# Moving the token transpose to slot 14, two batches ahead, and the bf16 split of q and k to GpSimd

### What does this kernel compute?

```python
mod = (_silu(c) @ wmod).reshape(8, 6, 1, -1)          # sa, ca, ga, sb, cb, gb
h = _layernorm(x) * (1 + ca) + sa
qkv = einsum('bnc,ce->bne', h, w_qkv)                 # q, k, v to 16 heads of 8
attn = softmax(einsum('bhnd,bhmd->bhnm', q, k) / sqrt(128))
x = x + ga * (einsum('bhnm,bhmd->bhnd', attn, v) merged @ w_out)
h = _layernorm(x) * (1 + cb) + sb
x = x + gb * moe(h)     # softmax router, top 2 of 8, silu(h @ w_gate) * (h @ w_up) @ w_down
```

### Which lines change?

A function `schedule(b)` takes the place of the table. The token transpose xT moves from slot 0, for batch b+1, to slot 14, for batch b+2 (batch 1's stays in slot 0 of the first round), and GpSimd's normalisation for it moves behind that of the second layer norm. For batches 1 to 7 ScalarE makes one float32 copy of q (and k) from PSUM in q_rest (k_rest), and GpSimd makes high, middle and low from it: cast, subtraction in place, cast, subtraction. VectorE's subtraction and ScalarE's middle cast are gone there. Batch 0 is as before.

```diff
-    TASKS = {
-        (0, 0): "xT", (0, 2): "max1", (1, 0): "q", (2, 0): "k", (3, 0): "o0", (4, 0): "o1", (4, 2): "max2",
-        (5, 0): "attnT", (6, 0): "proj", (8, 0): "v", (8, 2): "max3", (10, 0): "x1T", (11, 0): "router",
-        (12, 1): "max0", (15, 0): "combT",
-    }
+    def schedule(b):
+        plan = {(0, 2): ("max1", b), (4, 2): ("max2", b), (8, 2): ("max3", b), (12, 1): ("max0", b + 1),
+                (3, 0): ("o0", b - 1), (4, 0): ("o1", b - 1), (5, 0): ("attnT", b - 1), (6, 0): ("proj", b - 1),
+                (8, 0): ("v", b + 1), (10, 0): ("x1T", b - 1), (11, 0): ("router", b - 1), (14, 0): ("xT", b + 2),
+                (15, 0): ("combT", b - 1)}
+        if b == 0:
+            plan.update({(0, 0): ("xT", 1), (1, 0): ("q", 1), (2, 0): ("k", 1)})
+        else:
+            plan.update({(1, 0): ("q", b + 1), (2, 0): ("k", b + 1)})
+        return {at: task for at, task in sorted(plan.items()) if 0 <= task[1] < B}
...
+            def split(b, n, rest, high, middle, low):
+                pool.wait_ge(s[f"{n}_rest_ready"], b + 1)
+                pool.wait_ge(s[f"{n}_stored"], 16 * STORES * b)
+                pool.sem_inc(s["waited"])
+                nc.gpsimd.tensor_copy(high, rest[:]).then_inc(s[f"{n}_high"], 1)
+                pool.wait_ge(s[f"{n}_high"], b + 1)
+                nc.gpsimd.tensor_tensor(rest[:], rest[:], high, ALU.subtract).then_inc(s[f"{n}_step"], 1)
+                pool.wait_ge(s[f"{n}_step"], b)
+                pool.sem_inc(s["waited"])
+                nc.gpsimd.tensor_copy(middle, rest[:]).then_inc(s[f"{n}_mid"], 1)
+                low_part(b, low, rest, middle, f"{n}_mid", f"{n}_split")
...
             def body(b, par, first, last):        # GpSimd
-                if not last:
-                    normalise1(b + 1)
+                if first:
+                    normalise1(1)
                 split_max(b, 1)
                 if last:
                     split_weights(0)
                 else:
-                    low_q(b + 1)
+                    split_q(b + 1)
                 if not last:
-                    low_k(b + 1)
+                    split_k(b + 1)
                 split_max(b, 2)
...
                     normalise2(b - 1)
+                if b + 2 < B:
+                    normalise1(b + 2)
...
                 elif name == "q":                 # ScalarE; k likewise
                     act.wait_ge(s["misc_full"], use + 1)
                     if not (isinstance(b, int) and b == 0):
-                        act.wait_ge(s["q_stored"], 16 * STORES * b)
-                    nc.scalar.activation(q_parts[:, Q_HIGH, :], misc_f, ACT.Copy).then_inc(s["q_high"], 1)
+                        act.wait_ge(s["q_split"], b)
+                        nc.scalar.activation(q_rest[:], misc_f, ACT.Copy).then_inc(s["q_rest_ready"], 1)
+                    else:
+                        nc.scalar.activation(q_parts[:, Q_HIGH, :], misc_f, ACT.Copy).then_inc(s["q_high"], 1)
...
-                        if at == MIDDLE_Q and not last:
-                            middle_part(b + 1, q_parts[:, Q_MID, :], q_rest, "q_rest_ready", "q_mid")
-                        if at == MIDDLE_K and not last:
-                            middle_part(b + 1, k_parts[:, K_MID, :], k_rest, "k_rest_ready", "k_mid")
...
-                            if (t, j) in REST and not last:        # VectorE, (1, 2): q, (2, 2): k
-                                evacuate(None, b + 1, 1 - par, REST[t, j])
```

More of the change, by code:

```diff
@@ L50, in adaln_block, with misc_use @@
     LOADS = 2
-    TASKS = {
-        (0, 0): "xT", (0, 2): "max1", (1, 0): "q", (2, 0): "k", (3, 0): "o0", (4, 0): "o1", (4, 2): "max2",
-        (5, 0): "attnT", (6, 0): "proj", (8, 0): "v", (8, 2): "max3", (10, 0): "x1T", (11, 0): "router",
-        (12, 1): "max0", (15, 0): "combT",
-    }
+    def schedule(b):
[8 more added lines that the diff above has]
+        return {at: task for at, task in sorted(plan.items()) if 0 <= task[1] < B}
     PROJECT = ("xT", "q", "k", "v")
-    NEXT = PROJECT + ("max0",)
     OUTPUT = ("o0", "o1", "attnT", "proj", "x1T", "router", "combT")
[L63 to L82, removed]
+    BEFORE = PROJECT + ("max0",)
+    TURNS = [(b, at) for b in range(B) for at in schedule(b)]
+    def misc_use(b, at):
+        return len(BEFORE) + TURNS.index((b, at))
     def tail_use(n):
-        return len(BEFORE) + len(tasks(True, False)) + (B - 2) * len(tasks(False, False)) \
-            + len(tasks(False, True)) + n
+        return len(BEFORE) + len(TURNS) + n
     TAIL = OUTPUT
@@ L258, in adaln_block @@
             ln1_bn ln1_mv ln1_step ln1_ready ln1_scaled xn_ready
-            hT_ready q_high k_high q_rest_ready k_rest_ready q_mid k_mid q_split k_split v_ready
+            hT_ready q_high k_high q_rest_ready k_rest_ready q_mid k_mid q_split k_split q_step k_step v_ready
             q_stored k_stored stacked_first stacked
@@ L551, in low_k, with split_q, split_k @@
                 low_part(b, k_parts[:, K_LOW, :], k_rest, k_parts[:, K_MID, :], "k_mid", "k_split")
+            def split(b, n, rest, high, middle, low):
[9 more added lines that the diff above has]
+                low_part(b, low, rest, middle, f"{n}_mid", f"{n}_split")
+            def split_q(b):
+                split(b, "q", q_rest, q_parts[:, Q_HIGH, :], q_parts[:, Q_MID, :], q_parts[:, Q_LOW, :])
+            def split_k(b):
+                split(b, "k", k_rest, k_parts[:, K_HIGH, :], k_parts[:, K_MID, :], k_parts[:, K_LOW, :])
             pool.wait_ge(s["half_ready"], 1)
@@ L679, in evacuate @@
                     if not (isinstance(b, int) and b == 0):
-                        act.wait_ge(s["k_stored"], 16 * STORES * b)
-                    nc.scalar.activation(k_parts[:, K_HIGH, :], k_bank(b), ACT.Copy).then_inc(s["k_high"], 1)
+                        act.wait_ge(s["k_split"], b)
+                        nc.scalar.activation(k_rest[:], k_bank(b), ACT.Copy).then_inc(s["k_rest_ready"], 1)
+                    else:
+                        nc.scalar.activation(k_parts[:, K_HIGH, :], k_bank(b), ACT.Copy).then_inc(s["k_high"], 1)
                 elif name == "v":
@@ L729, in _ @@
                     middle_part(0, k_parts[:, K_MID, :], k_rest, "k_rest_ready", "k_mid")
-                evacuate(misc_use(0, None, None, name), 0, 0, name)
+                evacuate(BEFORE.index(name), 0, 0, name)
                 if name.startswith("max"):
@@ L733, in _ @@
                     place_max(0, 0, int(name[3:]))
-            MIDDLE_Q, MIDDLE_K, ROUTER_EXP = (2, 0), (3, 0), (12, 0)
+            ROUTER_EXP = (12, 0)
             STORE_MAX = {(1, 0): 1, (5, 0): 2, (9, 0): 3, (13, 0): 0}
@@ L770, in body @@
                             evacuate(None, b - 1, 1 - par, "router")
[L771 to L774, removed]
+                        name, of = schedule(b).get(at, (None, None))
+                        if name not in (None, "router") and not (last and name in ("x1T", "combT")):
+                            evacuate(misc_use(b, at), of, of % 2, name)
             over_batches(act, body)
@@ L855, in evacuate @@
                 if name == "q":
-                    dve.wait_ge(s["q_high"], b + 1)
-                    if not (isinstance(b, int) and b == 0):
-                        dve.wait_ge(s["q_split"], b)
+                    dve.wait_ge(s["q_high"], 1)
                     nc.vector.tensor_tensor(q_rest[:], misc_f, q_parts[:, Q_HIGH, :], ALU.subtract).then_inc(s["q_rest_ready"], 1)
                 elif name == "k":
-                    dve.wait_ge(s["k_high"], b + 1)
-                    if not (isinstance(b, int) and b == 0):
-                        dve.wait_ge(s["k_split"], b)
+                    dve.wait_ge(s["k_high"], 1)
                     nc.vector.tensor_tensor(k_rest[:], k_bank(b), k_parts[:, K_HIGH, :], ALU.subtract).then_inc(s["k_rest_ready"], 1)
@@ L984, in _ @@
                     row_max(0, 0, t, j)
-            REST = {(1, 2): "q", (2, 2): "k"}
+            LN2_STATS = {(6, 1): (0, 1), (7, 0): (2, 3), (7, 1): (4,)}
             SPLIT_DOWN, FIRST_BLOCK = (11, 0), (14, 1)
-            LN2_STATS = {(6, 1): (0, 1), (7, 0): (2, 3), (7, 1): (4,)}
             ROUTE = {(12, 1): softmax_sum, (13, 0): sort, (13, 1): pick, (14, 0): denominator}
@@ L1007, in body @@
                                 ROUTE[at](b - 1)
-                        name = TASKS.get(at)
+                        name, of = schedule(b).get(at, (None, None))
                         if last and half == 0 and t >= DRAIN and t % (SHARE * CH) == 1:
@@ L1015, in body @@
                         if last and name in ("x1T", "combT"):
[L1016 to L1019, removed]
+                            drain_task(misc_use(b, at), b - 1, name)
+                        if name not in (None, "q", "k"):
+                            evacuate(misc_use(b, at), of, of % 2, name)
             dve.wait_ge(s["top_const"], 1)
@@ L1237, in _ @@
             pe.wait_ge(s["mod_ready"], 3)
```

(10 more changed lines are left out.)

### What does the profiler show before the change?

How to read it: one execution, slowest core, us unless ns; L and a number is a source line. 1 busy time by engine, 2 the same in 40 slices (tenths; PEclk the granted TensorE clock), 3 DMA queues, 4 the chain that set the end, 5 groups by cost and what they waited for, 6 DMA issues and landing times.

```text
span 652.8 us, 10459 instructions
## 1 busy us (share of the span) xinstructions
PE 601.1 (92%) x3349; PEld 277.6 (43%) x3349; DVE 548.4 (84%) x1039; ACT 440.2 (67%) x837; POOL 267.9 (41%) x384
## 2 busy tenths in 40 slices
PE   4299999999999999999999999897999999999995
PEld 3112222332322322322322322236777777777773
DVE  3698889999999999999999999528788888888884
ACT  1207878879788788888878878774655555555552
POOL 4431112222222222222222212436576776776763
PEclk9757999999999999999999999999899999999998
DMA  7712703403404303404304401173244445444401
GB/s 190 174 64 52 223 4 87 144 19 84 148 20 97 135 20 92 141 20 98 133 21 99 133 20 47 47 204 104 98 131 153 132 135 154 134 132 152 136 19 33
DMA packets 49094, 65.77 MB, mean 101 GB/s; under 512 B 9544, under 2 KB 30544, under 8 KB 49040
## 3 DMA queue, kind: packets, MB, share of 16 engines
q1 hardware_dynamic: 46416, 64.32, 34.1%
q10 hardware_dynamic: 2624, 0.79, 0.5%
HBM read 47.26 MB, written 17.83 MB: 100 GB/s over the span
## 4 chain that ended last, share of the span: by engine, by line
PE 47%; DVE 20%; POOL 15%; ACT 8%; issue 7%; DMA 1%; SPq 1%; POOLq 0%; DVEq 0%; ACTq 0%
PE o_acc L1198 16%; PE s_row L1171 14%; POOL hid_lo L601 11%; DVE negmax L850 8%; DVE probs L1060 7%; PE s_col L1184 7%; ACT probs L645 3%; ACT hid_hi L786 3%; POOL h_lo L607 2%; PE misc L1136 1%; PE misc L1152 1%; PE misc L1122 1%; PE misc L1119 1%; DVE probs L1050 1%; SPq L306 1%
## 5 line engine op out<-in xcount | busy, mean ns | idle before, releaser
L850 DVE TENSOR_REDUCE negmax<-s_row 128x1 f32<-128x512 f32 x512 | 321.7, 682 | 32.1 <-PE s_row L1171 30.7
L645 ACT ACTIVATE probs<-s_col 128x512 f32<-128x512 f32 x512 | 273.3, 598 | 67.1 <-PE s_col L1184 64.1
L1171 PE MATMUL s_row<-k_stack,q_stack 64*128 64x512 bf16 x512 | 140.8, 402 | 23.2 <-DMA k_stack<-k_scr 10.9
L601 POOL TENSOR_TENSOR hid_lo<-probs,hid_hi 128x512 fp32r<-128x512 f32 x87 | 128.8, 1497 | 62.5 <-ACT hid_hi L786 62.5
L1198 PE MATMUL o_acc<-probs,v_aug 128*32 128x512 f32 x1024 | 136.4, 605 | 0.0
L1184 PE MATMUL s_col<-q_stack,k_stack 64*128 64x512 bf16 x512 | 127.4, 380 | 3.3 <-ACT probs L645 2.7
L786 ACT ACTIVATE hid_hi<-probs 128x512 fp32r<-128x512 f32 x88 | 55.7, 633 | 85.7 <-DVE probs L1060 85.7
L1171 PEld LDWEIGHTS s_row<-k_stack,q_stack 64*128 64x128 bf16 x512 | 35.4, 93 | 176.9 <-DVE negmax L850 133.7
L1060 DVE TENSOR_TENSOR probs<-probs,q_stack 128x512 f32<-128x512 f32 x56 | 61.9, 1106 | 15.4 <-POOL hid_lo L601 14.3
L509 POOL CAST negmax_parts<-negmax 128x16 bf16<-128x16 f32 x32 | 6.3, 198 | 166.1 <-DVE negmax L850 166.1
L1050 DVE TENSOR_TENSOR probs<-probs,s_col 128x512 f32<-128x512 f32 x88 | 59.5, 677 | 2.9 <-ACT probs L806 1.6
(11 more groups left out here) (138 smaller groups left out, 684.0 us busy)
## 6 DMA issues: line engine op xcount, KB each, us to landing
q_scr<-q_parts SPq DMA_DIRECT2D x48, 128.0 KB, 2.4
k_scr<-k_parts SPq DMA_DIRECT2D x48, 128.0 KB, 2.4
q_stack<-q_scr SPq DMA_DIRECT2D x8, 768.0 KB, 6.5
k_stack<-k_scr SPq DMA_DIRECT2D x8, 768.0 KB, 7.8
q_stack<-combT_scr SPq DMA_DIRECT2D x24, 256.0 KB, 3.4
k_stack<-combT_scr SPq DMA_DIRECT2D x16, 224.0 KB, 3.0
q_stack<-combT_scr SPq DMA_DIRECT2D x16, 192.0 KB, 2.8
q_stack<-combT_scr SPq DMA_DIRECT2D x16, 160.0 KB, 2.5
```

The costliest lines, as they stand in the source:

```text
L601: nc.gpsimd.tensor_tensor(hid_lo[k % HIDDEN][:], weighed[(par + k) % 2], hid_hi[k % HIDDEN][:], ALU.subtract).then_inc(s["hid_split"], 1)
L645: nc.scalar.activation(probs[t % 2][:, j, :], s_col[score_bank("col", u)][:], ACT.Exp, scale=INV_SCALE).then_inc(s["exp_done"], 1)
L850: nc.vector.tensor_reduce(negmax[n % 2][:, j, qc:qc + 1], s_row[score_bank("row", u)][:], AX.X, ALU.max, negate=True).then_inc(s["row_max" ...
L1171: nc.tensor.matmul(s_row[score_bank("row", u)][:], q_stack[par][at:at + KS, head // 2, P * qc:P * (qc + 1)], k_stack[par][at:at + KS, head ...
```

### How long did it take before?

| | |
|---|---|
| time, median of 3 (lowest to highest) | 655.14 us (653.71 to 657.55) |
| profiled execution: its own time / span | 654.47 / 652.8 us |
| busy, share of the span | PE 92%, DVE 84%, ACT 67%, POOL 41% |
| granted TensorE clock, mean | 0.968 |
| attention rounds | about 20 to 395 us |
| one round in the middle, 203 to 251 us | 48.0 us, TensorE clock 1.00 |

### What did the forecast say?

VectorE was taken as the fuller of two engines holding each other, with TensorE. Removing 1.36 us a round would give 9.5 us over seven rounds; half was counted, about 5 us, to 650.0 us, range 643.5 to 656.5.

### Faster or slower?

Run time stayed within half a per cent, down by 0.34%.

| | before | after |
|---|---|---|
| median (lowest to highest) of 20 runs each | 654.66 us (651.5 to 657.55) | 652.49 us (649.85 to 655.58) |
| ratio, 95% interval | | 0.9966 (0.9955 to 0.9976) |
| profiled execution, span | 652.8 us | 650.7 us |

The kernel became 2.2 us faster, 0.34%, where 5 us had been forecast.

A forecast was written before the change was run, and what follows sets the result against it.

The forecast's parts named there:

- half of VectorE's saving: Middle attention rounds: two subtractions leave VectorE, 1.36 us a round; half counted, 0.7 us a round, about 5 us in all.
- the waits of 0.48 and 0.31 us for scores: Slots making q and k: VectorE waits behind TensorE's products; the released VectorE was to wait partly longer there.
- The transpose only moves 0.6 us of TensorE work: Token transpose put in slot 14: said only to move 0.6 us of TensorE work, with no gain counted.
- ScalarE's two casts fewer: q and k passes on ScalarE: four near 0.6 us become two; no gain counted for it.
- the 2 to 3 us foreseen: GpSimd's q and k split: 5 us more work a round, both parts ending about 2 to 3 us later.
- The feared case: GpSimd's casts over 2 us each, stack loads late, TensorE waiting about 1.5 us a round: 664 us; slower given 0.11.

### Why the direction was right and the size wrong

A round is the attention of one batch, of 16 slots of four heads; q and k of the next batch are made in slots 1 and 2. Lengths of rounds and slots are those of the middle rounds.

**What bounded the kernel: wrong for the slots that were changed.** The prediction took VectorE, busy 44.65 of 48 us in a round, as the fuller of two engines that hold each other. In slot 2, with the k product, TensorE sets the length: two pairs of scores (0.55 us each), the product (1.05), the weighing (0.99) make 3.14 us, and slot 2 is 3.13 us before and after the change. VectorE's four maxima take 2.48 us back to back, so 0.65 us are free, as much as one subtraction. Slot 1, with the q product, is longer (3.76 us before, 3.50 after), as once a round the numbering of the three score banks skips there and a score must wait for the unit just before it; with the skip moved to slot 5, slot 1 is 3.13 us too. Two more runs show that it is TensorE that sets slot 2, and that VectorE has room in both. With the q and k products cut to a quarter of their tokens, slot 2 fell to 2.70 us and the round to 47.66. With two VectorE passes of 0.68 us each put back in the old places, slots 1 and 2 did not change.

The Trainium skill, Perfetto Trace Analysis, section Identifying the Most-Contended Engine, says to judge Vector by its occupancy and Tensor by the arithmetic it does against its peak and by its weight loads, and to optimise the most contended engine first. With VectorE busy 44.65 and weight loads 14.52 of 48 us, that points to VectorE; in slot 2 the measurement differs from it, where less work on TensorE shortened the slot by 0.43 us and less work on VectorE by nothing.

**The term that was mis-sized: half of VectorE's saving.** The prediction counted 0.7 of 1.36 us a round. It measured 0.25 to 0.26: putting the passes back made the round 48.35 us instead of 48.10. All of it is the k subtraction, which stood ahead of a maximum that TensorE waits for in slot 3: the slot's last row score came 0.89 us after the transposes of o0 with the subtraction there and 0.63 without it, and slot 3 went from 2.96 to 2.70 us. The q subtraction was free. That was so also with the skip in slot 5, so the skip is not the reason (the passes cost 0.25 us, in slot 3, there too). The prediction had the evidence in hand when it read the waits of 0.48 and 0.31 us for scores: an engine that runs dry within a slot gains nothing there from less work. It took half as a guess; laying the passes against the waits slot by slot would have priced the q subtraction at nothing.

**"The transpose only moves 0.6 us of TensorE work": wrong, and it was half of the gain.** Slot 0, which held the transposes, is 2.87 us with and without them, so its cost was not there. In the trace of before, ScalarE works without a pause from the exponentials of slot 0, through the 0.78 us pass that fills hT from the transposes, through the passes for the maxima and oT, to the exponentials that slot 1's scores wait for. With the transpose moved, ScalarE idles 0.27 us ahead of the pass for the maxima, and VectorE's maxima hold slot 1 instead. No run moved the pass and the transposes apart; that it was the pass is read from these waits. Moving the transpose alone, with the split as before, took the round from 48.61 to 48.35 us and the kernel to 652.59 us, a ratio of 0.9966 (0.9950 to 0.9982), as much as the whole change measured. In slot 14 it cost nothing: 3.24 us before and after. That the kernel became faster had been forecast from VectorE's work alone, and half of what the rounds gained came from this term, put at nothing: the right direction was in part luck.

**ScalarE's two casts fewer: rightly given no term.** With VectorE's passes back and ScalarE's casts still gone, the split's whole gain of the round was gone too.

**GpSimd: right, with less room than it looked.** A cast of 128x512 took 0.61 us where 0.7 had been estimated, the subtraction 1.15. k's low part ended 1.3 us later, counted from the first exponential of the round (11.2 before, 12.5 after), less than the 2 to 3 us foreseen. The first load of k_stack was issued 17.6 to 18.0 us into rounds 1 to 6 before and 17.6 to 18.6 after, and slot 8 stayed at 3.38 us. The feared case, late stacks and 664 us, did not come. It was near all the same. The prediction took 4.1 us from issue to landing; that load took 4.1 to 5.8 us in those rounds before and 4.2 to 6.1 after. With the new split and the transpose back in slot 0, one load was issued 18.8 us into its round and took 6.2 us, TensorE waited for k_stack, and the round took 49.23 us. With the transpose in slot 14, but the VectorE passes put back and the skip in slot 5, TensorE waited for k_stack too, and that round took 49.04 us. So the new split is what leaves the stacks little room.

**The main cause.** The 2.2 us came from rounds that were 0.51 us shorter, 0.25 for the transpose leaving slot 0 with its hT pass on ScalarE (the move alone shows it) and 0.26 for the k subtraction leaving VectorE ahead of slot 3 (putting the passes back shows it), and the rest of VectorE's 1.36 us lay where VectorE runs dry anyway. The split's share is shown in the rounds and not in the times: the move alone took 652.59 us and the whole change 652.49, while the changed kernel with the VectorE passes put back took 655.21.

**Why 2.2 us in the times and 3.1 in the rounds.** Seven rounds at 0.51 us would be 3.6 us; the sum of the profiled rounds is 3.1, as rounds 1 and 6 were 0.28 us longer than the middle ones. In both rounds the first exponential behind ScalarE's oT pass, in slot 9 of round 1 and slot 1 of round 6, started 0.84 us after that pass began instead of 0.55, with everything ahead of it in its usual place. The same delays came in all six kernels with the new split and in neither without it; with the skip in slot 5 the one in round 6 cost nothing. What brings them is not shown. Between the rounds and the times also stands the clock. In the profiled execution of the changed kernel, TensorE was granted 0.50 (1.2 GHz) from 418.9 to 422.4 us, in the last round, and slot 10 took 4.7 us instead of 3.3; the kernel before and all six experiments had 1.00 (2.4 GHz) in that part of the round, and last rounds of 44.3 to 44.8 us instead of 45.8. Grouped by the mean granted clock of the run, the kernels differ by more than their medians:

```
mean granted clock     before            after
0.964 to 0.966        655.40 us (15)    652.96 us (10)
0.967 to 0.969        655.03 us (13)    651.82 us  (7)
0.970 to 0.976        653.56 us (13)    650.35 us  (3)
```

That is 2.4 to 3.2 us at like clock (in brackets the number of runs; those of before were taken beside the experiments, and two at 0.963 are left out). The changed kernel's mean was 0.9670, before's 0.9685. Whether the change brings the lower clock or the 20 runs happened to have it stays open.

### What carries over to other kernels?

A busy share near the top does not say that an engine sets the time of a given slot. Before pricing work taken from it, list its waits in the very slots that hold the work: here the subtraction behind which VectorE ran dry was free, and the one ahead of an unbroken run, at whose end TensorE waited, was worth 0.26 us of its 0.68. And price a task that moves by every engine that serves it: here the slot of the transposes kept its length, and the path ran through their drain on ScalarE.

### What did the hardware show?

- VectorE's row maxima last 0.68 us each but start 0.60 us apart when nothing holds them (four in 2.48 us). Count x mean overstates the queue: 64 x 0.682 is 43.6 us, 64 x 0.60 is 38.4.
- The granted clock fell in one execution and not in another, with like work ahead of it. In the 4 us ahead of the four transposes of x1n in the last round, TensorE was busy 2.24 us with 14 matmuls before (417.85 to 421.85 us) and 2.23 us with 14 after (415 to 419 us). Both idled at the end of that stretch for GpSimd's x1n, the kernel after 0.93 us, and its clock fell to 0.50 at 418.9 us; the kernel before 0.94 us, and it kept 1.00:

```profile
421.91 0.63 PE L1148 MATMUL misc<-ident,x1n 128*128 128x128 f32 x4 [0.94 <-POOL x1n L471]
```

```profile
419.05 1.09 PE L1149 MATMUL misc<-ident,x1n 128*128 128x128 f32 x4 [0.93 <-POOL x1n L460]
```

The first is before, the second after, with the same four transposes at 0.63 and 1.09 us. The Trainium skill, TensorE: Matmul & The Clock Gate, Part 1, describes a gate with a half-rate and a full-rate state, set by how busy the array has lately been; both levels are in this trace, and the idle time just ahead does not by itself tell the two executions apart.
